# Bias columns carried by the first group's outer products, batch groups of 2, 4, 4, 4, 2, and a new stage order

### Which function is being tuned?

```python
def L0(x, adj_mx, alpha_train, w, d, fc_in_w, fc_in_b):
    x0 = x
    h = jnp.einsum('bnd,ed->bne', x, fc_in_w) + fc_in_b
    alph = jax.nn.sigmoid(alpha_train)[:, None]
    w_eff = w * jnp.clip(d, 0.0, 1.0) @ w.T
    dt = 1 / 8
    def euler_step(h, _):
        ax = jnp.einsum('nm,bmd->bnd', adj_mx, h)
        f = alph * 0.5 * (ax - h) + h @ w_eff - h + x0
        return (h + dt * f, None)
    h, _ = jax.lax.scan(euler_step, h, None, length=8)
    return h

def L1(x, support0, support1, node_vec1, node_vec2, W, b):
    adaptive = softmax(relu(node_vec1 @ node_vec2), axis=1)
    outputs = [x]
    for adj in (support0, support1, adaptive):   # conv: x * sum(adj, axis=1)
        x1 = x * jnp.sum(adj, axis=1)[None, :, None]
        outputs += [x1, x1 * jnp.sum(adj, axis=1)[None, :, None]]
    return jnp.concatenate(outputs, axis=2) @ W + b

x = layernorm(x + L0(x, adj, ...))
out = layernorm(x + L1(x, adj, adj, ...))
```

### Which lines change?

Of the three rounds of vector products, the first (with A1T) stays. The other two, and the turning back between them, go. Instead the four bias vectors are written, in a high and a low part, into four columns behind Z2, and O1 and O2 of group 0 multiply 260 columns in place of 256. VectorE takes the four result columns out of each bank (stages O1 and O2 of group 0). The 12 columns of V are then turned at once by vecT, and gbias uses 12 rows in place of 96.

So that the columns find room, the first group has two batches, and they lie in the last two of the four slots. The groups are 2, 4, 4, 4, 2 in place of 4, 4, 4, 2, 2. g_bias is ready only after O2 of group 0, so a new GpSimd stage, hb, adds it to h of group 0, and the stage base adds it to Z0 of group 1 (before: group 0). From group 2 on VectorE adds it in R (before: from group 1 on). T and sq1 of group 0 wait for hb. ORDER is new throughout; two places of it are shown.

```diff
-    SIZES = (4, 4, 4, 2, 2)
+    SIZES = (2, 4, 4, 4, 2)
...
+    EDGE = GB * D
+    FIRST_SLOT = [GB - SIZES[0]] + [0] * (G - 1)
...
-        Z2 = [sb(f"Z2_{part}", [P, NT, GB * D], F32R) for part in ("hi", "lo")]
-        U = [sb(f"U_{part}", [P, NT, GB * D], F32R) for part in ("hi", "lo")]
+        Z2 = [sb(f"Z2_{part}", [P, NT, GB * D + NV], F32R) for part in ("hi", "lo")]
+        U = [sb(f"U_{part}", [P, NT, GB * D + NV], F32R) for part in ("hi", "lo")]
...
         plain = spent[:, 4:8, :].rearrange("p (u b) d -> p u b d", u=2)
         binom = sb("binom", [P, STEPS + 1])
-        Qc = sb("Qc", [P, I3, 2, NV])
-        Qrow = sb("Qrow", [3 * KS, D])
-        fold = sb("fold", [KS + 2 * NV, NV])
+        Qc = sb("Qc", [P, I3, NV])
+        Qrow = sb("Qrow", [I3 * NV, D])
+        fold = sb("fold", [2 * NV, NV])
         V = sb("V", [P, NT, I3 * NV])
-        Vs = sb("Vs", [P, I3, NT, 2 * NV], F32R)
+        Vs = sb("Vs", [P, NT, 2 * NV], F32R)
...
+                 ("y1", 3), ("y2", 3), ("softe", 1), ("splitxT", 3), ("R", 2, 2), ("soft", 2), ("softn", 1),
+                 ("O1", 0, 0), ("O1", 0, 1), ("R", 2, 3), ("softe", 2), ("O1", 0, 2), ("R", 3, 0), ("y1", 4),
+                 ("R", 3, 1), ("O1", 0, 3), ("y2", 4), ("R", 3, 2), ("soft", 3), ("splitx", 5), ("R", 3, 3),
+                 ("splitxT", 4), ("O2", 0, 0), ("O2", 0, 1), ("O2", 0, 2), ("splitx", 6), ("softn", 2), ("O2", 0, 3),
+                 ("wp",), ("R", 4, 0), ("softe", 3), ("splitxT", 5), ("vecT",), ("y1", 5), ("R", 4, 1), ("gbias",),
+                 ("hb", 0), ("hb", 1), ("hb", 2), ("R", 4, 2), ("softn", 3), ("R", 4, 3), ("T", 0, 0), ("sq1", 0, 0),
+                 ("ss1", 0, 0), ("sq1", 0, 1), ("sd1", 0, 0), ("hb", 3), ("y2", 5), ("T", 0, 1), ("coef",),
+                 ("ss1", 0, 1), ("sq1", 0, 2), ("W", 0, 0, 0), ("R", 5, 0), ("R", 5, 1), ("sq2", 0, 0), ("R", 5, 2),
+                 ("T", 0, 2), ("y1", 6), ("splitxT", 6), ("sd1", 0, 1), ("splitx", 7), ("R", 5, 3), ("W", 0, 1, 0),
...
+                 ("sq2", 3, 1), ("R", 15, 0), ("R", 15, 1), ("nr2", 3, 0), ("W", 3, 2, 0), ("ss2", 3, 1),
+                 ("sd1", 3, 3), ("R", 15, 2), ("R", 15, 3), ("T", 3, 3), ("W", 3, 2, 1), ("sq2", 3, 2), ("O1", 4, 0),
+                 ("nr2", 3, 1), ("O1", 4, 1), ("W", 3, 3, 0), ("O1", 4, 2), ("ss2", 3, 2), ("W", 3, 3, 1),
+                 ("O1", 4, 3), ("sq2", 3, 3), ("nr2", 3, 2), ("ss2", 3, 3), ("O2", 4, 0), ("sq1", 4, 0),
...
+
+        def slots_of(g):
+
+            return slice(FIRST_SLOT[g], FIRST_SLOT[g] + SIZES[g])
+
+        def columns_of(g):
+            return slice(FIRST_SLOT[g] * D, (FIRST_SLOT[g] + SIZES[g]) * D + (0 if g else NV))
 
...
             def inner(n, t):
                 g, b = PLACE[n]
                 act.wait_ge(right_made, NT * n + t + 1)
-                if g and b == 0 and t == 0:
+                if (g > 1 and b == 0 or g == 1 and b == FIRST_SLOT[0]) and t == 0:
                     act.wait_ge(left_drained, left_at[("O1", g - 1, NT - 1)] + 1)
+                b += FIRST_SLOT[g]
                 bank = right[t % 2]
                 nc.scalar.activation(Z2[0][:, t, b * D:(b + 1) * D], bank[:, 2 * D:3 * D], ACT.Copy)
...
             def square1(g, u):
                 q = NT * g + u
-                act.wait_ge(left_drained, left_at[("O2", g, u)] + 1)
+                if g == 0:
+                    act.wait_ge(h_full, u + 1)
+                else:
+                    act.wait_ge(left_drained, left_at[("O2", g, u)] + 1)
                 if q:
...
 
             def base(t):
                 pool.wait_ge(gb_done, 1)
-                pool.wait_ge(base_made, NT * (GB - 1) + t + 1)
+                pool.wait_ge(base_made, NT * (STARTS[2] - 1) + t + 1)
                 nc.gpsimd.tensor_tensor(
                     Z0[:, t, :, :], Z0[:, t, :, :],
                     g_bias[:, t, :].unsqueeze(1).to_broadcast([P, GB, D]), ALU.add).then_inc(base_full, 1)
+
+            def h_bias(u):
+                pool.wait_ge(gb_done, 1)
+                pool.wait_ge(left_drained, left_at[("O2", 0, u)] + 1)
+                hu = unit(h, 0, u)
+                nc.gpsimd.tensor_tensor(
+                    hu, hu, g_bias[:, u, :].unsqueeze(1).to_broadcast([P, SIZES[0], D]), ALU.add).then_inc(h_full, 1)
 
             def deviation1(g, u):
                 if g == L:
...
-                if r == 1:
-                    dve.wait_ge(v_zeroed, 2)
-                rows = Vrow0 if r == 0 else Vrow[KS * r:KS * r + 2 * NV, :]
-                v.tensor_copy(rows, wide[0:2 * NV, r % 2, :]).then_inc(v_rows, 1)
-
-            def vec_back(r):
-                dve.wait_ge(v_back, r + 1)
-                made = turn[:, 256 + 64 * r:256 + 64 * r + NT * NV].rearrange("p (t c) -> p t c", t=NT)
-                if r == 0:
-                    dve.wait_ge(v_init, 6)
-                    v.tensor_copy(V[:, :, 2], made[:, :, 1]).then_inc(v_step, 1)
-                else:
-                    v.tensor_copy(V[:, :, NV * r:NV * r + NV], made).then_inc(v_step, 1)
-                vec_split(r)
+            def vec():
+                dve.wait_ge(v_made, 1)
+                v.tensor_copy(Vrow0, wide[0:2 * NV, 0, :]).then_inc(v_rows, 1)
+
+            def vec_back():
+                dve.wait_ge(v_back, 1)
+                dve.wait_ge(v_init, 6)
+                made = turn[:, 256:256 + NT * NV].rearrange("p (t c) -> p t c", t=NT)
+                v.tensor_copy(V[:, :, 2], made[:, :, 1]).then_inc(v_step, 1)
+                dve.wait_ge(v_step, 1)
+                v.tensor_copy(Z2[0][:, :, EDGE:EDGE + NV], V[:, :, 0:NV]).then_inc(v_step, 1)
+                dve.wait_ge(v_step, 2)
+                v.tensor_tensor(Z2[1][:, :, EDGE:EDGE + NV], V[:, :, 0:NV], f32(Z2[0][:, :, EDGE:EDGE + NV]),
+                                ALU.subtract).then_inc(v_near, 1)
 
             def vecT():
                 dve.wait_ge(q_turned, 1)
-                for j in range(I3):
-                    last = v.tensor_copy(Qrow[KS * j:KS * j + 2 * NV, :], turn[0:2 * NV, j * D:(j + 1) * D])
-                last.then_inc(q_copied, 1)
+                v.tensor_copy(Qrow[:, :], turn[0:I3 * NV, 0:D]).then_inc(q_copied, 1)
                 dve.wait_ge(v_turned, 1)
-                v.tensor_copy(Vrow[0:NV, :], wide[0:NV, 1, :]).then_inc(v_copied, 1)
+                v.tensor_copy(Vrow, wide[0:I3 * NV, 1, :]).then_inc(v_copied, 1)
 
             def bias_part():
                 made = wide[:, 1, :].rearrange("p (t d) -> p t d", t=NT)
...
-                if g and b == 0:
+                if g > 1 and b == 0 or g == 1 and b == FIRST_SLOT[0]:
                     dve.wait_ge(left_drained, left_at[("O2", g - 1, t)] + 1)
-                if g:
+                b += FIRST_SLOT[g]
+                if g > 1:
                     v.tensor_tensor(Z0[:, t, b, :], bank[:, 0:D], g_bias[:, t, :], ALU.add).then_inc(base_made, 1)
                 else:
                     v.tensor_copy(Z0[:, t, b, :], bank[:, 0:D]).then_inc(base_made, 1)
@@ -870,15 +876,25 @@
             def outer1(g, t):
                 dve.wait_ge(left_made, left_at[("O1", g, t)] + 1)
                 dve.wait_ge(right_copied, NT * STARTS[g + 1])
-                nb = SIZES[g]
-                z1 = flat(Z1[:, t, 0:nb, :])
-                v.tensor_tensor(z1, left[left_at[("O1", g, t)] % 2][:, 0:nb * D], z1,
+                z = slots_of(g)
+                if g == 0:
+                    made = left[left_at[("O1", 0, t)] % 2][:, SIZES[0] * D:SIZES[0] * D + NV]
+                    v.tensor_copy(U[0][:, t, EDGE:EDGE + NV], made).then_inc(v_mid, 1)
+                    v.tensor_copy(V[:, t, NV:2 * NV], made)
+                    dve.wait_ge(v_mid, 2 * t + 1)
+                    v.tensor_tensor(U[1][:, t, EDGE:EDGE + NV], made, f32(U[0][:, t, EDGE:EDGE + NV]),
+                                    ALU.subtract).then_inc(v_mid, 1)
+                z1 = flat(Z1[:, t, z, :])
+                v.tensor_tensor(z1, left[left_at[("O1", g, t)] % 2][:, 0:SIZES[g] * D], z1,
                                 ALU.add).then_inc(left_drained, 1)
 
             def outer2(g, u):
                 q = NT * g + u
                 dve.wait_ge(left_made, left_at[("O2", g, u)] + 1)
                 if g == 0:
+                    v.tensor_copy(V[:, u, 2 * NV:3 * NV],
+                                  left[left_at[("O2", 0, u)] % 2][:, SIZES[0] * D:SIZES[0] * D + NV])
+                elif g == 1:
                     dve.wait_ge(base_full, u + 1)
                 o = earlier(q)
                 if o is not None:
@@ -886,7 +902,7 @@
                     dve.wait_ge(sq1_done, o + 1)
                 nb = SIZES[g]
                 v.tensor_tensor(flat(unit(h, g, u)), left[left_at[("O2", g, u)] % 2][:, 0:nb * D],
-                                flat(Z0[:, u, 0:nb, :]), ALU.add).then_inc(left_drained, 1)
+                                flat(Z0[:, u, slots_of(g), :]), ALU.add).then_inc(left_drained, 1)
 
             def sum1(g, u):
```

(148 more changed lines are left out.)

### Where does the old version spend its time?

One profiled execution on the slowest core, in us unless ns is written; L12 is line 12 of the kernel. 1 busy time (PEld: TensorE's weight loads), 2 busy tenths in 40 slices (PEclk: granted clock), 3 DMA queues, 4 the chain that ended last, 5 costly groups with the idle time before them and its releaser, 6 DMA issues.

```text
span 406.8 us, 6072 instructions
## 1 busy us (share of the span) xinstructions
PE 391.2 (96%) x2099; PEld 344.1 (85%) x2099; DVE 236.9 (58%) x687; ACT 178.1 (44%) x497; POOL 150.2 (37%) x169
## 2 busy tenths in 40 slices
PE   7999999999999999999999999999999999999980
PEld 3678978799888989998888999988899999999980
DVE  7777444246326667553366754633576575758885
ACT  5625331233525345252433445342354634545564
POOL 2325210424750353423632235415421236423462
PEclk9999999999999999999999999999999999999996
DMA  7800210011010001110300202010000100010101
GB/s 247 268 2 1 77 53 0 18 61 53 0 52 2 1 2 30 50 52 0 105 0 2 77 1 79 27 53 0 2 26 0 34 21 27 0 53 2 41 15 52
DMA packets 16374, 16.11 MB, mean 40 GB/s; under 512 B 1564, under 2 KB 11036, under 8 KB 16344
## 3 DMA queue, kind: packets, MB, share of 16 engines
q1 hardware_dynamic: 16056, 15.20, 12.0%
q10 hardware_dynamic: 288, 0.52, 0.3%
HBM read 11.53 MB, written 4.19 MB: 39 GB/s over the span
## 4 chain that ended last, share of the span: by engine, by line
PE 88%; DVE 6%; ACT 2%; issue 1%; DMA 1%; POOLq 0%; SPq 0%; POOL 0%; ACTq 0%; DVEq 0%
PE left L288 14%; PE left L290 14%; PE left L289 14%; PE right_pair L288 9%; PE right_pair L290 8%; PE right_pair L289 8%; PE wide L288 4%; PE wide L290 4%; PE wide L289 4%; PE tail L290 2%; PE tail L289 2%; PE tail L288 2%; PE turn L1169 1%; DMA Z<-in_adjT 1%; ACT late L545 1%
## 5 line engine op out<-in xcount | busy, mean ns | idle before, releaser
L631 POOL TENSOR_TENSOR adapt<-adapt 128x256 f32<-128x256 f32 x32 | 23.6, 739 | 110.2 <-ACT adapt L521 110.0
L589 POOL TENSOR_TENSOR x_lo<-x_in,x_hi 128x512 fp32r<-128x512 f32 x15 | 19.5, 1301 | 55.7 <-ACT x_hi L458 55.6
L864 DVE TENSOR_TENSOR Z<-right_pair,g_bias 128x128 f32<-128x128 f32 x48 | 13.9, 290 | 32.2 <-ACT Z L481 31.7
L600 POOL TENSOR_TENSOR y0T_lo<-xt_in,y0T_hi 128x512 fp32r<-128x512 f32 x16 | 21.1, 1322 | 29.0 <-ACT y0T_hi L465 29.0
L480 ACT ACTIVATE Z_hi<-right_pair 128x128 fp32r<-128x128 f32 x64 | 17.5, 273 | 30.8 <-PE right_pair L290 30.6
L521 ACT ACTIVATE adapt<-tail,a 128x256 f32<-128x256 f32 x60 | 24.9, 467 | 12.1 <-PE tail L290 12.0
L288 PE MATMUL left<-U_hi,A3T_hi 128*128 128x512 f32 (+1 forms) x80 | 28.3, 354 | 0.0
L606 POOL TENSOR_TENSOR U_lo<-Z,U_hi 128x512 fp32r<-128x512 f32 (+1 forms) x20 | 21.4, 1076 | 18.4 <-ACT U_hi L488 18.4
L288 PE MATMUL left<-Z_hi,A3T_hi 128*128 128x512 f32 (+1 forms) x80 | 28.0, 350 | 0.0
L290 PE MATMUL left<-U_hi,A3T_lo 128*128 128x512 f32 (+1 forms) x80 | 28.0, 350 | 0.0
L290 PE MATMUL left<-Z_hi,A3T_lo 128*128 128x512 f32 (+1 forms) x80 | 28.0, 350 | 0.0
(11 more groups left out here) (261 smaller groups left out, 1197.3 us busy)
## 6 DMA issues: line engine op xcount, KB each, us to landing
xt_in<-in_xT SPq DMA_DIRECT2D x16, 256.0 KB, 3.0
x_in<-in_x SPq DMA_DIRECT2D x15, 256.0 KB, 3.0
out<-late SPq DMA_DIRECT2D x12, 256.0 KB, 2.4
late<-in_adjP SPq DMA_DIRECT2D x4, 256.0 KB, 5.7
out<-late SPq DMA_DIRECT2D x8, 128.0 KB, 1.8
Z<-in_adjT SPq DMA_DIRECT2D x3, 256.0 KB, 4.9
x_in<-in_x ACTq DMA_DIRECT2D x1, 256.0 KB, 2.9
Z<-in_adjT ACTq DMA_DIRECT2D x1, 256.0 KB, 4.8
```

The costliest lines, as they stand in the source:

```text
L589: nc.gpsimd.tensor_tensor(xs[1][:, n % 2, :, :].rearrange("p t d -> p (t d)"), x_in[:, n % GB, :], f32(xs[0][:, n % 2, :, :].rearrange("p ...
L600: nc.gpsimd.tensor_tensor(yT[0][1][:, n % 2, :], xt_in[:, n % GB, :], f32(yT[0][0][:, n % 2, :]), ALU.subtract).then_inc(xts_low, 1)
L631: nc.gpsimd.tensor_tensor(parts[:, 0, :, :], parts[:, 0, :, :], parts[:, 1, :, :], ALU.add).then_inc(adapt_sum, 1)
```

### What were the times without the change?

| what | value |
|---|---|
| time, median of 3 runs | 408.79 us (408.61 to 408.86) |
| the profiled execution's own time | 408.72 us |
| its span in the trace | 406.8 us |
| granted TensorE clock, mean | 0.992 of full speed |
| PE (TensorE matmul) busy | 391.2 us, 96% of the span, 2099 records |
| PEld (weight load) busy | 344.1 us, 85% |
| DVE (VectorE) busy | 236.9 us, 58% |
| ACT (ScalarE) busy | 178.1 us, 44% |
| POOL (GpSimd) busy | 150.2 us, 37% |
| DMA | 16.11 MB, mean 40 GB/s |
| chain of work that ended last | PE 88%, DVE 6%, ACT 2%, issue 1%, DMA 1% |

### What was expected?

TensorE was taken to bound the kernel where the change acts, so removed matmul time leaves the path: 408.8 - 5.1 + 0.2 + 0.5 = 404.4 us, between 402.0 and 407.2 us, with a chance of 0.9 for faster.

### What happened to the run time?

Run time went down by 1.2%.

The kernel takes 403.5 us (403.44 to 404.29) against 408.7 us before: a ratio of 0.9879, 95% interval 0.9866 to 0.9892. The profiled execution of the changed kernel took 403.55 us with a span of 401.8 us.

A forecast was written before the change was run, and what follows sets the result against it.

The forecast's parts named there:

- the work that TensorE no longer does: Bias products on TensorE: two vec rounds with A3T (3.7 us), the vback between (about 1.2 us), two vecT turns (0.2 us); 5.1 us less.
- The four columns: 96 matmuls of group 0, each four columns longer: under 0.4 us more, likelier 0.2 us.
- No wait for the bias of group 0: Chain gbias, hb, T of group 0: two R stages between cover it, so no wait was counted.
- The tail: Last stretch: the group before the last has four batches, not two, bringing more VectorE and ScalarE work; 0.5 us more.
- The sum: Whole kernel: 408.8 - 5.1 + 0.2 + 0.5 = 404.4 us.

### Why was the prediction right, and where its terms were off?

**The main cause is the matmul time that went, 5.2 us, on an engine that sets the time.** The prediction put the work that TensorE no longer does at 5.1 us: two rounds of eight 512-column matmuls for the bias vectors, the small matmuls that turn one result back, and two turns. With just this work put back into the changed kernel (results unused) the time went from 403.5 to 409.1 us. The stretch from the first R (the stage that combines x, y1 and y2 of a batch) to TensorE's end grew from 351.38 to 356.62 us, by 5.24 us; the kernel before has 356.69 us there. Order, groups and columns of the new kernel together are thus worth nothing that this stretch shows. Nor did waits get shorter: TensorE idles for 2.55 us in that stretch before the change and for 2.59 us after it.

The rounds were dear because a matmul with 8 or 4 weight columns starts the next one no sooner than one with 128: eight of them with 512 columns held TensorE for 1.85 us, 0.23 us each, as the full ones beside them. The profile gives a granted clock of 1.00 between 50 and 90 us, the upper of the two levels, 2.4 GHz. The Trainium skill, "TensorE: Matmul & The Clock Gate", section "Step-by-step: what each phase is for", says that one column of the moving operand enters the array in each cycle, which makes an estimate of 512 / 2.4 = 213 ns for such a matmul. The trace agrees that the moving columns and not the weight columns set the price, but it has 233 ns, 9% more, and that is the figure that counts here.

**The four columns** were put at 0.2 us, at most 0.4 us. Measured: 120.4 against 118.3 ns for one matmul, 0.2 us for 96.

**No wait for the bias of group 0** was forecast, and none came: GpSimd has the first addition done at about 116.4 us, and TensorE turns that unit at 117.42 us without waiting.

**The tail** was put at 0.5 us, because the group of four ahead of the last would bring more VectorE and ScalarE work into the last stretch. The sign was right, but the reason does not hold, so that the size came near is luck. In the last 40 us before TensorE's end VectorE is busy for 31.00 us before the change and 30.94 us after it, and ScalarE for 22.58 and 21.55 us. More work is found only in the 20 us ahead of those, where VectorE's busy time rises from 12.69 to 15.23 us and TensorE waits for nothing. What changed in the tail is where TensorE waits. It now waits 2.1 us between 370 and 377 us, in W (the product with the second layer's weights) of group 3 and in O2 (the second product with A3T) of group 4. In turn the wait of 1.2 us that the kernel before has at TensorE's last matmuls is gone, and so are two gaps of 0.8 us together ahead of W near 180 and 333 us. All its waits from the first R on come to about the same, 2.5 us before and 2.6 us after.

One cause of the new waits is shown: a wait for a slot of the second layer's sums (two slots for groups of four, four for groups of two). With a third slot VectorE's wait of 1.42 us for it was gone, but ScalarE's order kept TensorE waiting 0.68 of 1.29 us, and the time was 403.2 us, not set apart from 403.5 us. What did cost time is the part from TensorE's end to the end of the span, 0.38 us longer; its cause stays open.

**The sum** came out 0.9 us too high (404.4 against 403.5 us). In the spans of the two traces the time fell by 5.0 us, where 4.4 us were forecast. The 0.6 us between them all have one sign: 0.14 us are the removed work (5.24 against 5.1 us), 0.07 us went before the first R, 0.12 us are the tail (0.38 against 0.5 us), and 0.27 us are left in the stretch from the first R to TensorE's end (5.31 us, of which the removed work and the columns make 5.24 - 0.2 = 5.04). These 0.27 us are busy time and not waits, and were not taken apart. The other 0.3 us lie between the spans of two single runs and the medians, and in the kernel before, which took 408.7 us beside the changed one and 408.8 us when the sum was made.

**What the prediction left out** is that the old order would not have given the whole gain. The same rounds and the turning back, worth 4.9 us, left out of the kernel before in its own order (its bias then lacks two terms) brought only 3.7 us (405.1 us). TensorE came to R of batch 2 earlier than GpSimd had split that batch's transposed x, and waited 0.95 us for it. With that one split moved ahead in the list the kernel took 403.9 us. The new order has it ahead of GpSimd's next long split as well. The groups of 2, 4, 4, 4, 2 do not make the gain; they are there to make room for the four columns in a PSUM bank.

### What carries over to other kernels?

Where one engine is busy in the whole middle, add up what that engine no longer does, by the distance between starts; here that sum (5.1 us, 5.24 us when measured) was the gain, provided that the order let it through. When work is taken from the engine that sets the time, look at what the other engines finished under cover of that work: here a chain on GpSimd needed a new place in the list, and without it a quarter of the gain was lost. A narrow product cost its moving columns here, so a few columns beside a wide product of the same matrix were almost free, 0.2 us against the 3.7 us of two rounds of their own.

### What was not expected of the hardware?

A wait cost more than the idle time that the trace shows for it. In the run with the old order and the matmuls left out, the trace gives 0.95 us of idle time at R of batch 2. It counts from the end of the matmul before, which lasts 0.40 us, though 0.23 us is the usual distance between two such starts. The start of the waiting matmul is 77.81 - 76.45 = 1.36 us behind the one before, and the next follows 0.28 us later in place of 0.17 us: 1.24 us lost. With the wait taken away the stretch from the first R to TensorE's end shrank by 353.20 - 351.82 = 1.38 us; the 0.14 us between the two were not taken apart.
